# Two MLP layers by Strassen-like products: the order of the beginning, the order of the loads, and where matmul operands lie

## The chip, the core and the metric

One core of a Trainium2 chip runs the kernel. The metric is the device time in microseconds. The kernel before took 295.33 us, the median of three runs (295.11 to 295.46). In the profile, PE is TensorE's matmuls and PEld its weight loads, DVE is VectorE, ACT ScalarE, POOL GpSimd, SP SyncE; a q behind a name (SPq, ACTq) is the engine's queue of DMA issues.

## The reference

The input x has 2 batches of 1024 tokens with 256 features, all in float32. Layer 0 picks one of 64 weight matrices for each batch and adds its product to x. Layer 1 runs three two-layer MLPs with 1024 hidden features on the result: one of five experts, picked for each batch, and two shared ones. Their sum, weighted by a gate that the first token decides, is added again.

```python
x = x + einsum('bsd,bdh->bsh', x, W[cat_ids]) + b[cat_ids][:, None, :]
s0 = relu(x @ swi[0]) @ swo[0]
s1 = relu(x @ swi[1]) @ swo[1]
eo = relu(x @ wi[type_label]) @ wo[type_label]
gate_in = concatenate([eo[:, 0], s0[:, 0], s1[:, 0]])
w = softmax(relu(gate_in @ g1) @ g2)
x = x + eo * w[0] + s0 * w[1] + s1 * w[2]
```

## The kernel before

Tokens are cut into four tiles of 512: (batch, half). Two tiles make a pair, and an MLP of one kind is applied to a pair in one pass; `PASSES` lists six passes of (kind, pair). The expert differs between the batches, so its two passes come first. A pass has four groups of 256 hidden features, so there are N = 24 groups j.

**Precision.** Each operand of a matmul is split in two float32r parts, hi and lo, and a product is three matmuls of 128x128 weights with 512 moving columns: hi with hi, hi with lo, lo with hi (`three`). ScalarE casts the hi part; VectorE or GpSimd subtracts it from the raw value for the lo part. So weights `staged` become `m_hi` and `m_lo`, the tokens `x1` become `part_hi` and `part_lo`, sums of tokens `t_raw` become `t_hi` and `t_lo`, hidden values become `h_hi` and `h_lo`, and for layer 0 `x` and `w_raw` become `x_hi`, `x_lo`, `w_hi`, `w_lo`.

**Group.** Groups 0 and 1 (`DIRECT` = 2) compute their hidden values with eight plain block products, in four `direct(j, i)` of two products each: 24 matmuls a group. Groups 2 to 23 need seven block products by sums of tokens and of weights (`product(j, n)`), 21 matmuls. Each group has eight outputs (`output(j, u)`), 24 matmuls that add into `acc`. In the main loop the outputs of group j - 1 are put between the products of group j. Layer 0 takes 48 matmuls. Together these are 48 + 48 + 462 + 576 = 1134 matmuls of 512 columns; the gate has ten small ones.

**Order on TensorE** (L699 to L750): 18 warm-up products (36 passes), layer 0 of batch 0 and of batch 1, group 0's direct products, group 1's with the outputs of group 0 between them, then the main loop.

**Loads.** ScalarE's queue issues x of batch 0 in four parts, loads the expert's number into a register and issues groups 0 and 1 (L336 to L339). SP issues the layer-0 weights and bias of batch 0, x of batch 1, the layer-0 weights of batch 1 and, as GpSimd frees one of the two `staged` buffers, the later groups (L198 to L215). An address that depends on an input needs a register load ahead of the issue (`value_load`).

**Other engines.** Each has one list of instructions, worked off in order. ScalarE's first casts are at L340 to L356, GpSimd's first splits at L270 to L279: x and w of batch 1, then the weights of groups 0 and 1, then the sums of tokens of pair 0 (`pair_sums`). VectorE's are at L491 to L514; `make_x1` adds a layer-0 result and the bias to x1.

**Layout.** The tensors lie one behind the other, each at a multiple of 32 bytes in a partition. `x1` to `g1_sb` begin at 128 modulo 512 (their sizes are multiples of 512). `ones` and the small tensors about it move the place on by 320, so `x_hi`, `x_lo`, `w_raw`, `w_hi`, `w_lo`, `y`, `h_hi` and `h_lo` begin at 448 modulo 512. `y` and part of `h_hi` take over the room of the layer-0 tensors. All steps within the tensors are multiples of 512 bytes.

Of the kernel before, what the change touches and what calls it, by code (L numbers as in the profile page):

```python
# [5 lines left out]
P = 128  # L6
# [12 lines left out]
WARMUP = 18  # L19
# [4 lines left out]
RAW_A21, RAW_WO, RAW_A11, RAW_A12, RAW_A22, RAW_S = 0, 128, 640, 768, 896, 1024  # L24
# [11 lines left out]
N = len(PASSES) * GROUPS  # L36

# [6 lines left out]
def build(nc, x_t, cat_w, cat_b, mlp_w, mlp_ids, cat_ids, g1, g2, out_t):  # L44
# [8 lines left out]
    with ExitStack() as ctx:  # L53
# [17 lines left out]
        m_lo = sb("m_lo", [P, SLOTS, SPLIT], F32R)  # L71
        kept = sb("kept", [P, 3, TOK])
# [12 lines left out]
        mix = sb("mix", [P, B, 3])  # L85


        with ExitStack() as early:
            x_hi = sb("x_hi", [P, B, HALVES, DC, TOK], F32R, early)
            x_lo = sb("x_lo", [P, B, HALVES, DC, TOK], F32R, early)  # L90
            w_raw = sb("w_raw", [P, B, DC * D], F32, early)
            w_hi = sb("w_hi", [P, B, DC * D], F32R, early)
            w_lo = sb("w_lo", [P, B, DC * D], F32R, early)
        y = sb("y", [P, KEPT, 2, DC * TOK])
        h_hi = sb("h_hi", [P, 2, 4, TOK], F32R)
        h_lo = sb("h_lo", [P, 2, 4, TOK], F32R)
# [10 lines left out]
        w_loaded = [sem(f"w_loaded{b}") for b in range(B)]  # L107
        bias_loaded = sem("bias_loaded")
        staged_loaded = [sem(f"staged_loaded{i}") for i in range(2)]
        g_loaded = sem("g_loaded")  # L110
# [56 lines left out]
        def load_x(eng, b):  # L167
            for t in range(HALVES):
                for d in range(DC):
                    eng.dma_start(x1_part(b, t, d), x_t[b][:, d, t * TOK:(t + 1) * TOK]).then_inc(x_loaded[b][t][d], 16)  # L170
# [623 lines left out]
```

## Time and profile before

| | |
|---|---|
| median of three runs | 295.33 us |
| time of the profiled execution | 292.34 us |
| its span, first to last instruction | 290.3 us |
| PE busy | 273.7 us (94%), 1180 matmuls |
| PEld, DVE, ACT, POOL busy | 220.7, 162.2, 147.9, 165.1 us |
| mean granted TensorE clock | 0.992 of full speed |
| first matmul behind the warm-up | 10.34 us from the span's start |
| first product of group 2 | 49.45 us |

The busy time of PE is modelled (matmuls overlap), so the spacing of their starts tells more than the share. Times in the rows below count from the span's start.

### The profile page before, as it was taken

The numbers are of one execution on the slowest core, as the hardware profiler recorded it, in microseconds if no ns is written. First come the engines' busy times: TensorE is split into PE (matmuls) and PEld (weight loads), VectorE is DVE, ScalarE is ACT, GpSimd is POOL, SyncE is SP. The second block draws the span as 40 slices with busy tenths as digits, with TensorE's granted clock in tenths as the row PEclk, the third lists the DMA queues.
The fourth block names the chain that finished last, engine by engine and source line by source line (L and its number), as shares of the span: only waits on it lengthen the run. The fifth ranks groups of instructions, "written<-read, shape, count | busy, mean of one in ns | idle before, by whom it ended". The sixth has DMA issues, their size and how long they took to land.

```text
span 290.3 us, 3470 instructions
## 1 busy us (share of the span) xinstructions
PE 273.7 (94%) x1180; PEld 220.7 (76%) x1180; DVE 162.2 (56%) x234; ACT 147.9 (51%) x254; POOL 165.1 (57%) x173
## 2 busy tenths in 40 slices
PE   8569497999999999999999999999999999999994
PEld 8348375777888888888888888888888888888883
DVE  3587215795456435545544465552664457775673
ACT  0561326575666564656564555455645456546320
POOL 0473474999995894992794374265257157344000
PEclk9999979999999999999999999999999999999998
DMA  6802050122022202201202220220220120200007
GB/s 197 309 0 75 0 181 0 72 76 72 2 72 72 75 0 72 72 11 65 72 2 72 72 72 2 72 72 2 75 72 20 52 75 0 72 0 2 1 6 284
DMA packets 6609, 18.31 MB, mean 63 GB/s; under 512 B 1088, under 2 KB 1088, under 8 KB 6592
## 3 DMA queue, kind: packets, MB, share of 16 engines
q1 hardware_dynamic: 5728, 16.00, 16.3%
q10 hardware_dynamic: 864, 2.10, 2.1%
q8 instruction: 9, 0.15, 0.2%
q14 instruction: 8, 0.07, 0.1%
HBM read 16.00 MB, written 2.10 MB: 62 GB/s over the span
## 4 chain that ended last, share of the span: by engine, by line
PE 83%; POOL 8%; SPq 3%; ACT 2%; issue 1%; DMA 1%; DVE 1%; POOLq 0%
PE acc L579 42%; PE chain L579 21%; PE right L579 11%; PE left L579 6%; POOL m_lo L229 3%; SPq L194 2%; POOL t_raw L229 2%; PE acc L596 2%; DMA bias<-cat_b 1%; PE corner L579 1%; POOL staged L229 1%; POOL x_lo L229 1%; SPq L170 1%; POOL staged L238 1%; ACT m_hi L296 1%
## 5 line engine op out<-in xcount | busy, mean ns | idle before, releaser
L229 POOL TENSOR_TENSOR m_lo<-staged,m_hi 128x896 fp32r<-128x896 f32 (+2 forms) x48 | 82.2, 1721 | 82.5 <-ACT m_hi L296 80.9
L579 PE MATMUL acc<-h_hi,m_hi 128*128 128x512 f32 x192 | 76.1, 396 | 0.0
L579 PE MATMUL acc<-h_hi,m_lo 128*128 128x512 f32 x192 | 75.8, 395 | 0.0
L579 PE MATMUL acc<-h_lo,m_hi 128*128 128x512 f32 x192 | 75.6, 394 | 0.0
L315 ACT COPY kept<-chain 128x512 f32<-128x512 f32 x66 | 38.8, 587 | 54.3 <-PE chain L579 54.3
L579 PEld LDWEIGHTS acc<-h_hi,m_lo 128*128 128x128 f32 x192 | 36.3, 189 | 8.6
L579 PEld LDWEIGHTS acc<-h_lo,m_hi 128*128 128x128 f32 x192 | 36.2, 189 | 8.4
L579 PEld LDWEIGHTS acc<-h_hi,m_hi 128*128 128x128 f32 x192 | 36.2, 188 | 7.7
L414 DVE SCALAR_TENSOR_TENSOR h_lo<-left,h_hi 128x512 fp32r<-128x512 f32 x24 | 16.6, 692 | 36.0 <-ACT h_hi L327 36.0
L229 POOL TENSOR_TENSOR staged<-staged 128x128 f32<-128x128 f32 x66 | 30.5, 477 | 1.7
L419 DVE TENSOR_TENSOR left<-left,kept 128x512 f32<-128x512 f32 x22 | 15.3, 696 | 26.5 <-PE left L579 26.5
L414 DVE SCALAR_TENSOR_TENSOR h_lo<-corner,h_hi 128x512 fp32r<-128x512 f32 x24 | 16.6, 692 | 19.4 <-ACT h_hi L327 19.4
L579 PE MATMUL chain<-t_hi,m_hi 128*128 128x512 f32 x66 | 26.7, 405 | 0.2 <-ACT kept L315 0.2
L419 DVE TENSOR_TENSOR corner<-right,kept 128x512 f32<-128x512 f32 x22 | 15.4, 699 | 20.1 <-ACT kept L315 20.1
L327 ACT ACTIVATE h_hi<-corner 128x512 fp32r<-128x512 f32 x24 | 14.4, 598 | 23.4 <-DVE corner L419 19.7
L579 PE MATMUL chain<-t_hi,m_lo 128*128 128x512 f32 x66 | 26.1, 396 | 0.0
L579 PE MATMUL chain<-t_lo,m_hi 128*128 128x512 f32 x66 | 25.8, 391 | 0.0
L327 ACT ACTIVATE h_hi<-right 128x512 fp32r<-128x512 f32 x24 | 14.4, 599 | 22.0 <-DVE right L419 19.1
L296 ACT CAST m_hi<-staged 128x896 fp32r<-128x896 f32 x24 | 22.6, 942 | 0.0
L327 ACT ACTIVATE h_hi<-left 128x512 fp32r<-128x512 f32 x24 | 14.4, 602 | 12.9 <-PE left L579 10.6
L414 DVE SCALAR_TENSOR_TENSOR h_lo<-right,h_hi 128x512 fp32r<-128x512 f32 x24 | 16.6, 692 | 5.6 <-ACT h_hi L327 2.7
L414 DVE SCALAR_TENSOR_TENSOR h_lo<-chain,h_hi 128x512 fp32r<-128x512 f32 x24 | 16.3, 681 | 2.8 <-ACT h_hi L327 2.8
(95 smaller groups left out, 441.8 us busy)
## 6 DMA issues: line engine op xcount, KB each, us to landing
staged<-mlp_w SPq DMA_DIRECT2D x22, 512.0 KB, 3.3
x<-x_t ACTq DMA_DIRECT2D x4, 256.0 KB, 4.3
x<-x_t SPq DMA_DIRECT2D x4, 256.0 KB, 6.0
staged<-mlp_w ACTq DMA_DIRECT2D x2, 512.0 KB, 6.5
out_t<-x SPq DMA_DIRECT2D x2, 512.0 KB, 3.3
out_t<-x SPq DMA_DIRECT2D x4, 256.0 KB, 2.9
g_sb<-g SPq DMA_DIRECT2D x1, 768.0 KB, 4.8
w_raw<-cat_w SPq DMA_DIRECT2D x2, 256.0 KB, 4.4
```

The lines of the kernel that those rows point to most:

```text
L170: eng.dma_start(x1_part(b, t, d), x_t[b][:, d, t * TOK:(t + 1) * TOK]).then_inc(x_loaded[b][t][d], 16)
L194: cat = sp.value_load(cat_ids[0:1, b:b + 1], min_val=0, max_val=CATS - 1)
L229: return nc.gpsimd.tensor_tensor(out, a, b, ALU.subtract)
L238: nc.gpsimd.tensor_tensor(s1, a21, a22, ALU.add).then_inc(sums_ready, 1)
L296: nc.scalar.copy(m_hi[:, j % SLOTS, 0:PLAIN], staged[:, j % 2, RAW_WO:RAW_S]).then_inc(m_hi_ready, 1)
L315: nc.scalar.copy(kept[:, n, :], chain[:]).then_inc(kept_ready, 1)
L327: nc.scalar.activation(h_hi[:, j % 2, i, :], hidden[i][:], ACT.Relu).then_inc(h_hi_ready, 1)
L414: nc.vector.scalar_tensor_tensor(out=h_lo[:, j % 2, i, :], in0=hidden[i][:], scalar=0.0, in1=h_hi[:, j % 2, i, :].bitcast(F32), op0=ALU.ma ...
L419: nc.vector.tensor_tensor(out[:], product[:], kept[:, n, :], ALU.add).then_inc(hidden_ready, 1)
L579: last = nc.tensor.matmul(out[:], half[:, slot, at:at + P], moving, start=(start and n == 0), stop=(stop and n == 2), skip_group_check=True)
L596: last = nc.tensor.matmul(acc[t][d][:], w[:, b, at:at + P], x_part(x, b, t, i), start=(n == 0), stop=(n == len(passes) - 1))
```

## The change

Five things change together.

1. TensorE runs layer 0 of batch 0, the direct products of groups 0 and 1, layer 0 of batch 1, the outputs of group 0, then the main loop. Within layer 0 the lo part of the weights of a half comes directly behind its hi part. The warm-up has 16 products instead of 18.
2. Layer-0 weights are loaded, cast and split in two halves each. The first two groups' weights are loaded, cast and split in two parts: the 512 columns of the first layer (A11 to A21), then the 512 of the second (WO). For this A21 moves behind A22 in the input, and the direct groups read it there.
3. All group loads are issued on SP: layer 0 of batch 0, groups 0 and 1, x of batch 1, layer 0 of batch 1, then the later groups. g1 and g2 wait for the end of layer 0. ScalarE issues only x of batch 0, with a small Relu between the halves.
4. ScalarE, VectorE and GpSimd work in the order that follows from this. VectorE splits the layer-0 weights of batch 1 and half of its x; GpSimd the other half.
5. `w_raw`, `w_hi`, `w_lo` lie behind `m_lo` and share their room with `kept` and `g1_sb`; `h_hi` and `h_lo` lie ahead of `x_hi`, and `table` (32 bytes as laid out) and an unused `fill` of 160 bytes are put ahead of them. All matmul operands then begin at 128 modulo 512.

```diff
-WARMUP = 18
+WARMUP = 16
...
-RAW_A21, RAW_WO, RAW_A11, RAW_A12, RAW_A22, RAW_S = 0, 128, 640, 768, 896, 1024
+RAW_A21, RAW_S = 896, 1024
...
+PAD = 40
...
+        with ExitStack() as early:
+            w_raw = sb("w_raw", [P, B, DC * D], F32, early)
+            w_hi = sb("w_hi", [P, B, DC * D], F32R, early)
+            w_lo = sb("w_lo", [P, B, DC * D], F32R, early)
...
+        table = sb("table", [P, 1])
+        sb("fill", [P, PAD])
+        h_hi = sb("h_hi", [P, 2, 4, TOK], F32R)
+        h_lo = sb("h_lo", [P, 2, 4, TOK], F32R)
         with ExitStack() as early:
             x_hi = sb("x_hi", [P, B, HALVES, DC, TOK], F32R, early)
             x_lo = sb("x_lo", [P, B, HALVES, DC, TOK], F32R, early)
-            w_raw = sb("w_raw", [P, B, DC * D], F32, early)
-            w_hi = sb("w_hi", [P, B, DC * D], F32R, early)
-            w_lo = sb("w_lo", [P, B, DC * D], F32R, early)
         y = sb("y", [P, KEPT, 2, DC * TOK])
...
-            eng.dma_start(staged[:, j % 2, 0:RAW_S],
-                          mlp_w[bank, j % GROUPS:j % GROUPS + 1].rearrange("a k p n -> p (a k n)")
-                          ).then_inc(staged_loaded[j % 2], 16)
+            if j < DIRECT:
+                eng.dma_start(staged[:, j % 2, A11:RAW_S], group_weights(bank, j, slice(A11, RAW_S))).then_inc(staged_loaded[j % 2], 16)
+                eng.dma_start(staged[:, j % 2, WO:A11], group_weights(bank, j, slice(WO, A11))).then_inc(wo_loaded[j], 16)
+            else:
+                eng.dma_start(staged[:, j % 2, 0:RAW_S], group_weights(bank, j, slice(0, RAW_S))).then_inc(staged_loaded[j % 2], 16)
+        def nth(j, i):
+            return i + 1 if j < DIRECT else NTH[i]
+        def first_part(j):
+            return j + 1 if j < DIRECT else 2 * j + 1
+        def second_part(j):
+            return DIRECT + j + 1 if j < DIRECT else 2 * j + 2
...
-                sp.dma_start(w_raw[:, b, :], cat_w[bass.ds(cat, 1)].rearrange("a p d n -> p (a d n)")).then_inc(w_loaded[b], 16)
-                sp.dma_start(bias[:, b, :], cat_b[bass.ds(cat, 1)].rearrange("a p d -> p (a d)")).then_inc(bias_loaded, 16)
+                for d in range(DC):
+                    sp.dma_start(w_raw[:, b, d * D:(d + 1) * D], cat_w[bass.ds(cat, 1), :, d].rearrange("a p n -> p (a n)")
+                                 ).then_inc(w_loaded[b][d], 16)
+                sp.dma_start(bias[:, b, :], cat_b[bass.ds(cat, 1)].rearrange("a p d -> p (a d)")).then_inc(bias_loaded[b], 16)
             load_layer0(0)
-            load_x(sp, 1)
-            load_layer0(1)
             for q, (kind, _) in enumerate(PASSES):
                 if kind == 0:
                     mlp = sp.value_load(mlp_ids[0:1, q:q + 1], min_val=0, max_val=EXPERTS - 1)
...
                 else:
                     bank = slice(EXPERTS + kind - 1, EXPERTS + kind)
                 for j in range(q * GROUPS, (q + 1) * GROUPS):
-                    if j < 2:
-                        continue
-                    sp.wait_ge(m_split, 2 * (j - 1))
+                    if j >= 2:
+                        sp.wait_ge(m_split, second_part(j - 2))
                     load_group(sp, bank, j)
+                    if j == 1:
+                        for t in range(HALVES):
+                            load_x(sp, 1, t)
+                        load_layer0(1)
                 if q == 0:
+                    sp.wait_ge(layer0_done, B * HALVES * DC)
...
+            def split_first(j, second):
+                at, to = (WO, A11) if second else (A11, RAW_S)
+                pool.wait_ge(m_hi_ready, second_part(j) if second else first_part(j))
+                subtract(m_lo[:, j % SLOTS, at:to], staged[:, j % 2, at:to], m_hi[:, j % SLOTS, at:to].bitcast(F32)).then_inc(m_split, 1)
...
-            for t in range(HALVES):
...
+            split_first(0, False)
+            split_first(1, False)
+            for d in range(DC):
+                pool.wait_ge(x_hi_ready[1], d + 1)
+                subtract(x_part(x_lo, 1, 0, d), x1_part(1, 0, d), x_part(x_hi, 1, 0, d).bitcast(F32)).then_inc(x_split[1][0], 1)
+            split_first(0, True)
+            split_first(1, True)
             pool.wait_ge(x1_ready, 4)
             pair_sums(0)
-            for j in range(2, N):
+            for j in range(DIRECT, N):
...
+            def split_first_hi(j, second):
+                at, to = (WO, A11) if second else (A11, RAW_S)
+                if second:
+                    act.wait_ge(wo_loaded[j], 16)
+                else:
+                    act.wait_ge(staged_loaded[j % 2], 16)
+                nc.scalar.copy(m_hi[:, j % SLOTS, at:to], staged[:, j % 2, at:to]).then_inc(m_hi_ready, 1)
...
-            load_x(act, 0)
...
+            load_x(act, 0, 0)
+            act.wait_ge(ones_ready, 1)
+            nc.scalar.activation(table[:], ones[:, 0:1], ACT.Relu)
+            load_x(act, 0, 1)
+            for d in range(DC):
+                w_hi_of(0, d)
+            for d in range(DC):
+                x_hi_of(0, 1, d)
+            split_first_hi(0, False)
+            part_hi_of(0)
+            part_hi_of(1)
             act.wait_ge(x1_ready, 3)
             nc.scalar.copy(t_hi[:, 1, 0, :], x1_part(0, 1, 0)).then_inc(b12_hi_ready, 1)
             part_hi_of(2)
-
...
+            split_first_hi(1, False)
+            hidden_hi(0, 0)
+            x_hi_of(1, 0, 0)
+            hidden_hi(0, 1)
+            x_hi_of(1, 0, 1)
+            hidden_hi(0, 2)
+            split_first_hi(0, True)
+            hidden_hi(0, 3)
+            for d in range(DC):
+                w_hi_of(1, d)
+            split_first_hi(1, True)
+            for d in range(DC):
+                x_hi_of(1, 1, d)
+            for i in range(4):
+                hidden_hi(1, i)
+            for n in range(4):
+                t_hi_of(0, n)
+            split_hi(DIRECT)
+            split_hi_sums(DIRECT)
...
-            for t in range(HALVES):
...
+            for i in range(4):
+                hidden_lo(0, i)
+            for d in range(DC):
+                w_lo_of(1, d)
+            for d in range(DC):
+                x_lo_of(1, 1, d)
+            dve.wait_ge(bias_loaded[1], 16)
+            make_x1(1, 0, 0)
+            for i in range(4):
+                hidden_lo(1, i)
+            make_x1(1, 0, 1)
+            make_x1(1, 1, 0)
+            make_x1(1, 1, 1)
+            for i in range(4):
+                dve.wait_ge(t_hi_ready, i + 1)
+                subtract(t_lo[:, 0, i, :], t_raw[:, i, :], t_hi[:, 0, i, :].bitcast(F32)).then_inc(t_split, 1)
...
+                for i in range(DC):
                     at = i * D + d * P
-                    last = nc.tensor.matmul(acc[t][d][:], w[:, b, at:at + P], x_part(x, b, t, i),
-                                            start=(n == 0), stop=(n == len(passes) - 1))
+                    for n, (w, x) in enumerate(((w_hi, x_hi), (w_hi, x_lo), (w_lo, x_hi))):
+                        if t == d == n == 0:
+                            pe.wait_ge(w_hi_ready, b * DC + i + 1)
+                        if d == n == 0:
+                            pe.wait_ge(x_split[b][t], i + 1)
+                        if t == d == 0 and n == 2:
+                            pe.wait_ge(w_split[b], i + 1)
+                        if b and i == n == 0:
+                            pe.wait_ge(x1_ready, t * DC + d + 1)
+                        last = nc.tensor.matmul(acc[t][d][:], w[:, b, at:at + P], x_part(x, b, t, i),
+                                                start=(i == n == 0), stop=(i == DC - 1 and n == 2))
...
-            for b in range(B):
+            def layer0_of(b):
                 for t in range(HALVES):
                     for d in range(DC):
                         layer0(b, t, d)
-            for j in range(N):
...
+            layer0_of(0)
+            for j in range(DIRECT):
+                for i in range(4):
+                    direct(j, i)
+            layer0_of(1)
+            for u in range(8):
+                output(0, u)
+            for j in range(DIRECT, N):
                 product(j, 1)
```

## Rows read from the trace of the kernel before

**Rows 1.** TensorE's waits: waiter <- releaser: us in total, times, longest us.
```profile
PE left L579 <- POOL m_lo L229: 3.7, 1, 3.7
PE acc L596 <- ACT w_hi L344: 2.9, 1, 2.9
```
**Rows 2.** The chain of waits ahead of group 2: start us, us, what.
```profile
47.30 3.80 POOL m_lo L229 x2
```
**Rows 3.** TensorE in order of time, beginning: start us, us, line, operation, tiles, count.
```profile
1.06 6.40 PE L701 MATMUL left<-ones 128*128 128x128 f32 x36 [1.06 <-DVE ones L491]
10.34 0.50 PE L596 MATMUL acc<-x_hi,w_hi 128*128 128x512 f32 x1 [2.89 <-ACT w_hi L344]
...
26.71 0.39 PE L579 MATMUL left<-part_hi,m_lo 128*128 128x512 f32 x1
...
30.80 0.39 PE L579 MATMUL right<-part_hi,m_lo 128*128 128x512 f32 x1
...
36.96 0.63 PE L579 MATMUL acc<-h_lo,m_hi 128*128 128x512 f32 x1
...
38.24 0.63 PE L579 MATMUL corner<-t_lo,m_hi 128*128 128x512 f32 x1
...
49.45 0.50 PE L579 MATMUL chain<-part_hi,m_hi 128*128 128x512 f32 x1 [1.61 <-POOL m_lo L229]
```
**Rows 4.** Stretch table of TensorE: from:to, us, busy us (count), clock, DMA, GB/s.
```profile
49.45:286.50 237.05, 236.80 (x1024) 1.00 0.15 51
```
**Rows 5.** The chain of waits: one steady group, and the last 36 matmuls.
```profile
109.82 0.70 PE right L579 x3
...
120.23 0.70 PE right L579 x3
...
278.25 8.26 PE acc L579 x36
```
**Rows 6.** The chain of waits: the gate's first small matmuls.
```profile
223.66 0.78 PE left L737 x8
```
**Rows 7.** DMA issues of SP and ScalarE in order of time, beginning.
```profile
2.67 0.41 SPq L195 DMA_DIRECT2D w_raw<-cat_w  x1
...
3.65 1.96 SPq L170 DMA_DIRECT2D x<-x_t  x4
10.47 0.35 SPq L195 DMA_DIRECT2D w_raw<-cat_w  x1
...
0.75 1.84 ACTq L170 DMA_DIRECT2D x<-x_t  x4
6.45 0.86 ACTq L173 DMA_DIRECT2D staged<-mlp_w  x2
```
**Rows 8.** DMA issues by line: count, KB each, median us to landing.
```profile
w_raw<-cat_w SPq DMA_DIRECT2D x2, 256.0 KB, 4.4
out_t<-x SPq DMA_DIRECT2D x4, 256.0 KB, 2.9
```
**Rows 9.** ScalarE's groups by shape: count | busy us, mean ns | idle before.
```profile
L344 ACT CAST w_hi<-w_raw 128x512 fp32r<-128x512 f32 x1 | 0.6, 613 | 0.0
```
**Rows 10.** VectorE in order of time: one split without and one beside GpSimd's.
```profile
16.10 0.69 DVE L401 TENSOR_TENSOR part_lo<-x,part_hi 128x512 fp32r<-128x512 f32 x1
...
21.33 2.60 DVE L401 TENSOR_TENSOR part_lo<-x,part_hi 128x512 fp32r<-128x512 f32 x1
```
**Rows 11.** GpSimd's groups by shape: count | busy us, mean ns | idle before.
```profile
L229 POOL TENSOR_TENSOR m_lo<-staged,m_hi 128x896 fp32r<-128x896 f32 x24 | 52.4, 2181 | 80.9 <-ACT m_hi L296 80.9
L229 POOL TENSOR_TENSOR staged<-staged 128x128 f32<-128x128 f32 x66 | 30.5, 477 | 1.7
L229 POOL TENSOR_TENSOR m_lo<-staged,m_hi 128x512 fp32r<-128x512 f32 x22 | 28.9, 1313 | 1.7
...
L229 POOL TENSOR_TENSOR t_raw<-x 128x512 f32<-128x512 f32 x8 | 10.8, 1352 | 0.0
L229 POOL TENSOR_TENSOR x_lo<-x,x_hi 128x512 fp32r<-128x512 f32 x4 | 6.0, 1510 | 13.2 <-ACT x_hi L348 13.2
```

More of the change, by code:

```diff
@@ L106, in build @@
         x_loaded = [[[sem(f"x_loaded{b}{t}{d}") for d in range(DC)] for t in range(HALVES)] for b in range(B)]
-        w_loaded = [sem(f"w_loaded{b}") for b in range(B)]
-        bias_loaded = sem("bias_loaded")
+        w_loaded = [[sem(f"w_loaded{b}{d}") for d in range(DC)] for b in range(B)]
+        bias_loaded = [sem(f"bias_loaded{b}") for b in range(B)]
         staged_loaded = [sem(f"staged_loaded{i}") for i in range(2)]
+        wo_loaded = [sem(f"wo_loaded{i}") for i in range(DIRECT)]
         g_loaded = sem("g_loaded")
@@ L321, in hidden_hi @@
                 if j < DIRECT:
[L322 removed]
+                    act.wait_ge(direct_done, 4 * j + i + 1)
                 elif i == 1:
@@ L380, in _ @@
                         nc.scalar.copy(y_part(q, 0, d), acc[0][d][:]).then_inc(y_first, 1)
-                if j == 1:
-                    for n in range(4):
-                        t_hi_of(0, n)
                 if j == 2:
@@ new lines, in _ @@
+            for i in range(4):
+                hidden_lo(0, i)
+            for d in range(DC):
+                w_lo_of(1, d)
+            for d in range(DC):
+                x_lo_of(1, 1, d)
[9 more added lines that the diff above has]
+                subtract(t_lo[:, 0, i, :], t_raw[:, i, :], t_hi[:, 0, i, :].bitcast(F32)).then_inc(t_split, 1)
@@ new lines, in _ @@
+            for j in range(DIRECT, N):
+                q = (j - 1) // GROUPS - 1
+                dve.wait_ge(left_done, before(j, 1) + 1)
+                dve.wait_ge(kept_ready, before(j, 3) + 1)
+                add_kept(left, left, 0)
+                if j % GROUPS == 1 and q >= 0:
+                    for d in range(DC):
+                        if q < KEPT:
+                            dve.wait_ge(outputs_done, acc_done(q, 1, d))
+                            nc.vector.tensor_copy(y_part(q, 1, d), acc[1][d][:]).then_inc(y_second, 1)
+                        else:
+                            add_acc(q, 1, d)
+                hidden_lo(j, 0)
+                dve.wait_ge(right_done, before(j, 2) + 1)
+                dve.wait_ge(kept_ready, before(j, 3) + 3)
+                add_kept(corner, right, 2)
+                hidden_lo(j, 2)
+                if j == KEPT * GROUPS + GROUPS:
+                    add_acc(KEPT, 0, 0)
+                dve.wait_ge(right_done, before(j, 2) + 2)
+                add_kept(right, right, 1)
+                hidden_lo(j, 1)
+                if j == KEPT * GROUPS + GROUPS:
+                    add_acc(KEPT, 0, 1)
+                hidden_lo(j, 3)
@@ L684, in output @@
                 if d == 0:
-                    pe.wait_ge(h_split, 4 * j + NTH[i])
+                    pe.wait_ge(h_split, 4 * j + nth(j, i))
+                if u == 0 and j < DIRECT:
+                    pe.wait_ge(m_split, second_part(j))
                 if first:
@@ L705, in _ @@
                         layer0(b, t, d)
-            for j in range(N):
-                if j < DIRECT:
-                    direct(j, 0)
-                    output(j - 1, 0)
-                    direct(j, 2)
-                    output(j - 1, 1)
-                    output(j - 1, 2)
-                    direct(j, 1)
-                    output(j - 1, 3)
-                    output(j - 1, 4)
-                    direct(j, 3)
-                    output(j - 1, 5)
-                    output(j - 1, 6)
-                    output(j - 1, 7)
-                    continue
+            layer0_of(0)
[5 more added lines that the diff above has]
+                output(0, u)
+            for j in range(DIRECT, N):
                 product(j, 1)
```

191 lines of the change are left out of this document (57 added, 134 removed).

## The prediction

> **What bounds the kernel now.** I read the waits of TensorE first: it idles little, and what it waits for is the beginning. The longest single wait is 3.7 us for a weight split of GpSimd (m_lo), the next 2.9 us for the layer-0 weights at the start [rows 1]. The chain of waits says the same of the last stall: two m_lo splits of GpSimd, 3.80 us together, stand directly ahead of the first product of group 2 [rows 2]. Then TensorE's instructions in order of time: warm-up from 1.06 to 7.46, first layer-0 matmul at 10.34, first product of group 2 at 49.45 [rows 3]. By then 120 of the 1134 long matmuls are done (48 of layer 0, 48 direct ones, 24 outputs). At the best interval of the trace, 0.227 us, they need 27.3 us; the stretch from 10.34 took 39.1, so 11.8 us of it are lost, and the wait for the start comes on top. From 49.45 to the last matmul at 286.50 TensorE is busy for 236.80 of 237.05 us [rows 4]: there only the interval between matmuls can give anything. That interval has three values. The direct matmuls of group 0 run at (30.80 - 26.71) / 18 = 0.2272 us [rows 3]; a steady group of 45 (21 of products, 24 of outputs) takes 120.23 - 109.82 = 10.41 us, so 0.2313; the last 36, all outputs, take 8.26, so 0.2294 [rows 5].
>
> **Part 1: the place of the operands.** In the kernel before, the tensors lie one behind the other; m_hi, m_lo, part and t begin at 128 bytes modulo 512, and behind the ten small tensors x, w and h begin at 448. So direct matmuls have both operands at one place, outputs have weights at 128 and moving data at 448, and a steady group changes between the two kinds eight times. The three intervals sort in this way: one place 0.2272, always two places 0.2294, mixed 0.2313. After, `table` (32 bytes as laid out) and the fill (160) move x and h by 192 to 640, which is 128 modulo 512, and w now lies behind m_lo, also at 128. Every matmul is then of the first kind. I take 0.2267 for all of them (0.2272 read off rounded starts, and the direct stretch begins with a few that are still settling). Bounds: 0.2313, if the place isn't the cause, and no gain beyond 0.2267, since no stretch shows less. From the first product of group 2 on there are 1024 matmuls, ten of them the small ones of the gate [rows 4]; those cost 0.78 for eight [rows 6], 0.9 for ten, and 0.2 with restarts. So 1014 x 0.2267 = 229.9, + 1.1, + 0.2 for settling after the gate, + 0.2 for the last to end = 231.4 instead of 237.05: 5.7 us gained.
>
> The Trainium skill speaks against this part (SBUF — State Buffer, section "SBUF: two separate sides"): within the engines only the port pair that VectorE and GpSimd share causes contention, and TensorE waits on nobody there. By that rule a new place buys nothing; the rows above speak against it, and the rival below carries it.
>
> **Part 2: the first matmul.** Removed: two warm-up matmuls, four passes of some 0.11 us, so the warm-up ends at 7.0. The layer-0 weights are loaded and split in halves, and the table load of ScalarE moves ahead of all casts. The weights' DMA is issued at 2.67 [rows 7] and lands after 4.4 us (median of two) [rows 8], at 7.1; the first half can be there earlier. A cast of half a 128x512 tile costs at most its 0.62 [rows 9]. The second half of x of batch 0 is now issued behind the table load, so it takes less from the weights. Bounds for the first matmul: 7.0 (warm-up) and 8.0; I take 7.3. Layer 0 of batch 0 needs 24 x 0.23 = 5.5, to 12.8.
>
> **Part 3: the first direct group.** What ends last here is a new chain on SP. The expert's number is now loaded into SP's register behind the layer-0 issues: SP got so far at 3.65, and with one issue more it does at 4.05. A register load cost at most 2.67 us at the start, 10.47 - 5.61 = 4.86 on SP behind the x loads, and 6.45 - 2.59 = 3.86 on ScalarE behind four x loads [rows 7]. The last is nearest (as much queued ahead, the same number read): group 0's load is issued at 7.9 (6.7 to 8.9). Its first part, 256 KB, takes as long as the 256 KB of an output, 2.9 [rows 8] (to 4.4): 10.8. ScalarE waits for it, and behind that wait stand its two casts of part, so these can't run earlier: cast 0.62 to 11.4, the two of part to 12.5. VectorE's two part_lo cost 0.69 each alone, and up to 2.60 beside a GpSimd split [rows 10]; GpSimd's m_lo of 1.31 [rows 11] runs from 11.4 to 12.75 and holds the first back: 13.45 and 14.1. So the first direct matmul comes at 14.1, after an idle time of 1.3 us (bounds 12.8 and 16.5).
>
> From there four VectorE operations in a row (two x1, t_lo, part_lo) of about 0.69 end at 16.95; TensorE comes to the third direct product at 14.1 + 12 x 0.2267 = 16.8, so 0.3 is lost with the restart. The 48 direct matmuls end at 14.1 + 10.9 + 0.3 = 25.3, layer 0 of batch 1 at 30.75, the outputs of group 0 at 36.2; with settling, the first product of group 2 at 36.3. Against 49.45 that is 13.15 us.
>
> **What hides beside it.** The other loads (three parts of groups 0 and 1, x and weights of batch 1) now stand on SP behind group 0's. Four group issues and four x issues of about 0.45 end near 11.6; another register load of 4.86 brings batch 1's weights to 16.5, landed by 21; TensorE asks for them at 25.3. Without that cover each microsecond counts in full from 25 on. GpSimd: m_lo of group 1 ends at 18.2 (ScalarE casts it after part 2, at 16.85); then two x_lo at 1.51, two splits at 1.31, four t_raw at 1.35, four sums at 0.48, m_lo 2.18 and 1.31 [rows 11]: 21.2, 23.8, 29.2, 31.2, 33.4, 34.7. TensorE asks at 36.3 and, for the last, nine matmuls later at 38.3, so 3 us are spare. With 3.80 for the last two, the worst that the trace has [rows 2], it is still in time; what GpSimd loses beyond 3 us counts in full. The load of group 2 waits for GpSimd's third split (22.5) and is there before 27. The wait for g1 behind layer 0 stands on SP ahead of group 4's load, which waits longer anyway. Late next is VectorE: batch 1's first x1 ends at 27.5, four h_lo and the second x1 at 0.69 each bring it to 31.0, and the second output of group 0 asks for that at 31.4.
>
> **Sum.** Span 290.3 - 13.15 - 5.7 = 271.4; the profiled execution took 292.34, so 273.4 for one after. The median of the runs is 295.33, 3.0 above the profiled one; I take the same 18.9 off: 276.4 us.
>
> **Rivals.** *The place buys nothing* (0.17). The interval stays at 0.2313, because something else in the mixed order sets it, such as the change of PSUM bank or the waits between products. For: the products of a steady group have both operands at one place and are still slow. Against: direct products change banks and wait too, at 0.2272. Then 1014 x 0.0046 = 4.7 us come back: 281.1. This is where the skill's rule named above would lead.
>
> *The beginning stalls longer* (0.20). One mechanism: ScalarE's queue is blocked by the wait for group 0's weights, with part's casts behind it. With a register load of 4.86 and a landing of 4.4 the weights come at 13.3 instead of 10.8; VectorE's splits then meet GpSimd's at up to 2.60. That is 2.5 to 4 us: 279 to 280.5. For: SP's own register load was the slowest. Against: at 4.05 fewer loads are queued than at 5.61.
>
> *Slower than before* (0.03). The idle time ahead of the first direct group grows until the granted clock falls to its half level, 1.2 GHz, as it fell after the 3.7 us wait; there the interval was (38.24 - 36.96) / 3 = 0.427 [rows 3], 0.2 us more each. To use up 18.9 us, 95 of the 96 matmuls ahead of group 2's outputs would have to run at it. Before, eight did. An idle time of 1.3 us instead of 3.7 speaks against it; that the beginning is still short of loads speaks for it.
>
> *The change does half of what it says* (0.05): the place counts, but products and outputs in turn still disturb each other, and the interval stays at the 0.2294 of the outputs alone. That is 1014 x 0.0027 = 2.7 us back: 279.1.
>
> **Chances and range.** My forecast has 0.55. Its own range is 274.5 to 278.5 (the start 7.0 to 8.0, the direct group 12.8 to 15.5). Reaching to the cases of 279 to 281.1 and a little of both together, the range is 273.0 to 283.0. Faster by over 0.2% 0.95; within 0.2%, which is about what a measurement of this kernel can tell from no change, 0.02; slower 0.03.
>
> **What would show it.** Right: first layer-0 matmul at 7 to 8; first direct one at 12.8 to 15.5, released by VectorE's part_lo, with ScalarE's m_hi cast and the DMA of group 0 ahead of it; group 2's first product near 36; 45 matmuls in 10.2 us in the middle of the span and no idle time behind 36. Wrong: a steady group still at 10.4 (place); the third direct product, batch 1's layer 0 or group 2 waiting for GpSimd by over 1 us (my count of its queue); a granted clock at half before 36; an idle time in the steady part that the slower matmuls had covered.

## The result, and the profile after

The changed kernel takes 271.9 us, the median of ten runs (271.54 to 272.01), beside 295.22 us for the kernel before in the same rounds: a ratio of 0.921, interval [0.919, 0.924]. The forecast was 276.4 us with a range of 273.0 to 283.0. The sign was right, but the time lies 4.5 us below the forecast and 1.1 us outside the range. The profiled execution took 271.52 us, its span is 269.7.

TensorE's waits in the changed kernel (waiter, releaser: us in total, times, longest us) have shrunk to the one for `ones` at the very start; both waits of [rows 1] are gone:

```profile
PE left L757 <- DVE ones L546: 1.1, 1, 1.1
```

The page of the changed kernel, parts 1 and 2: busy us with share and count, then the granted clock in 40 slices. TensorE is busy for 98% of the span, and no slice shows a reduced clock:

```profile
PE 265.0 (98%) x1176; PEld 220.2 (82%) x1176; DVE 160.0 (59%) x239; ACT 148.4 (55%) x257; POOL 160.9 (60%) x170
...
PEclk9999999999999999999999999999999999999999
```

TensorE in order of time (start us, us, line, operation, tiles). The end of each matmul is modelled, so read the starts: the first long matmul is at 7.43 ([rows 3]: 10.34), the first direct one at 13.01, directly behind layer 0:

```profile
7.43 0.48 PE L655 MATMUL acc<-x_hi,w_hi 128*128 128x512 f32 x1
...
12.78 0.39 PE L655 MATMUL acc<-x_hi,w_lo 128*128 128x512 f32 x1
13.01 0.39 PE L638 MATMUL left<-part_hi,m_hi 128*128 128x512 f32 x1
```

From the warm-up to the last matmul, the chain of waits (start us, us, what) contains TensorE alone, in the new order: layer 0, direct products, layer 0 of batch 1, outputs. Two outputs at the same place of neighbouring groups give the length of a steady group, 237.53 - 227.33 = 10.20 us ([rows 5]: 10.41); the last 36 matmuls take 8.17 ([rows 5]: 8.26):

```profile
24.05 5.44 PE acc L655 x24
29.49 5.44 PE acc L638 x24
34.93 0.68 PE chain L638 x3
...
227.33 2.72 PE acc L638 x12
...
237.53 2.72 PE acc L638 x12
...
257.93 8.17 PE acc L638 x36
```

The table of stretches (a view that sums each engine's busy time between two moments), from group 2's first product to the last matmul (from:to, us, TensorE's busy us and count, those of weight loads, VectorE, ScalarE and GpSimd, clock, DMA share, GB/s). This is 231.36 us where [rows 4] shows 237.05:

```profile
34.77:266.13 231.36, 231.32 (x1025) 191.21 (x1023) 132.02 (x204) 129.75 (x223) 140.17 (x149) 1.00 0.15 52
```

So between the two profiled executions the span fell by 290.3 - 269.7 = 20.6 us: group 2 begins 14.7 earlier (49.45 to 34.77), the stretch behind it is 5.7 shorter (237.05 to 231.36), and the end behind the last matmul 0.2 shorter (3.8 to 3.6).

### The profile page after: what moved, and what is told of

It is laid out like the page before. It is cut to its first block, busy times and chain, and to the rows that moved or that the text cites. A ratio compares the mean times of both kernels' runs of the same rounds, so it can differ in the third digit from the quotient of the medians.

```text
span 269.7 us, 3474 instructions
## 1 busy us (share of the span) xinstructions
PE 265.0 (98%) x1176; PEld 220.2 (82%) x1176; DVE 160.0 (59%) x239; ACT 148.4 (55%) x257; POOL 160.9 (60%) x170
## 4 chain that ended last, share of the span: by engine, by line
PE 98%; DVE 0%; issue 0%
PE acc L638 48%; PE chain L638 23%; PE right L638 12%; PE left L638 7%; PE acc L655 4%; PE left L757 2%; PE corner L638 1%; PE left L786 0%; DVE x L533 0%; DVE ones L546 0%; PE left L792 0%
## 5 line engine op out<-in xcount | busy, mean ns | idle before, releaser
L257 POOL TENSOR_TENSOR m_lo<-staged,m_hi 128x512 fp32r<-128x512 f32 (+1 forms) x48 | 81.5, 1705 | 80.2 <-ACT m_hi L333 65.5
L638 PE MATMUL acc<-h_hi,m_hi 128*128 128x512 f32 x192 | 74.7, 389 | 0.0
L638 PE MATMUL acc<-h_hi,m_lo 128*128 128x512 f32 x192 | 74.7, 389 | 0.0
L638 PE MATMUL acc<-h_lo,m_hi 128*128 128x512 f32 x192 | 74.7, 389 | 0.0
L460 DVE SCALAR_TENSOR_TENSOR h_lo<-corner,h_hi 128x512 fp32r<-128x512 f32 x24 | 16.6, 691 | 16.5 <-ACT h_hi L369 16.5
L638 PE MATMUL chain<-t_hi,m_hi 128*128 128x512 f32 x66 | 25.9, 393 | 0.0
L333 ACT CAST m_hi<-staged 128x896 fp32r<-128x896 f32 x22 | 20.8, 944 | 0.0
L257 POOL TENSOR_TENSOR t_lo<-t_raw,t_hi 128x512 fp32r<-128x512 f32 x12 | 15.3, 1297 | 2.5 <-ACT t_hi L376 2.5
```

Source lines behind the costliest of these rows:

```text
L257: return nc.gpsimd.tensor_tensor(out, a, b, ALU.subtract)
L333: nc.scalar.copy(m_hi[:, j % SLOTS, 0:PLAIN], staged[:, j % 2, 0:PLAIN]).then_inc(m_hi_ready, 1)
L460: nc.vector.scalar_tensor_tensor(out=h_lo[:, j % 2, i, :], in0=hidden[i][:], scalar=0.0, in1=h_hi[:, j % 2, i, :].bitcast(F32), op0=ALU.ma ...
L638: last = nc.tensor.matmul(out[:], half[:, slot, at:at + P], moving, start=(start and n == 0), stop=(stop and n == 2), skip_group_check=True)
```

## Experiments: the place

**Undone alone.** The fill ahead of x, h and y is made longer, so that these tensors lie at 448 modulo 512 again; the weights stay at 128. All else is the changed kernel.

```diff
-PAD = 40
+PAD = 120
```

> The changed kernel with a longer fill (PAD 120 instead of 40), so that x, h and y begin at 448 modulo 512 again while m, part, t and w stay at 128. Nothing else differs. Theory 'place': the interval in the steady part returns to 0.2313 us (10.41 us for a group of 45), and some 1038 long matmuls with outputs among them cost 4.7 us more; layer 0 of both batches, now with two places, loses some 0.2 us: 276.5 to 277 us. Rival 'unbroken stream' (the interval is short because TensorE no longer stalls at the beginning, and the place does nothing): 10.20 us for a group and 271.9 us as the changed kernel.

Measured: 276.4 us (276.31 to 276.55), 4.5 more than the changed kernel. Nothing waits longer; every steady group is slower. The chain of waits of this kernel, at the same two outputs, with the two products behind the first, and the last 36:

```profile
231.48 2.75 PE acc L638 x12
234.23 0.70 PE chain L638 x3
234.93 0.69 PE left L638 x3
...
241.89 2.75 PE acc L638 x12
...
262.72 8.26 PE acc L638 x36
```

A group takes 10.41 us and the last 36 take 8.26, which are the values of [rows 5]. So the longer interval of before was the place, not the order of the work or the stalls in the beginning. The stretch from group 2's first product to the last matmul, which takes 231.36 us in the changed kernel, takes 235.93 here (columns as above):

```profile
35.05:270.98 235.93, 235.92 (x1025) 191.33 (x1023) 133.74 (x203) 129.72 (x223) 140.07 (x149) 1.00 0.15 51
```

**Done alone.** A tensor of 192 bytes in the kernel before, and nothing else:

```diff
+        sb("fill", [P, 48])
```

> The kernel before with a fill of 192 bytes ahead of x_hi, so that x, w, y and h begin at 128 modulo 512 as m, part and t do; its order and loads are untouched. Theory 'place': a steady group falls from 10.41 to 10.20 us, 1038 matmuls gain 4.7 us each 0.0045, and the stalls of the beginning stay: 295.2 - 4.8 = 290.4 us. Rival 'unbroken stream': no change, 295.2 us, because the stalls of the beginning are all still there.

Measured: 288.89 us beside 293.4, a ratio of 0.981 [0.973, 0.989]: 4.5 us less by the medians, 5.6 by the ratio. The last 36 outputs take 8.17 in its chain of waits, where [rows 5] has 8.26; the group shown spans 10.22:

```profile
234.43 2.74 PE acc L580 x12
...
244.65 2.72 PE acc L580 x12
...
275.25 8.17 PE acc L580 x36
```

Here the stretch from group 2's first product to the last matmul takes 232.78 us, where [rows 4] has 237.05. So the place alone shortens it by 4.3 us in this direction and by 4.6 (235.93 - 231.36) in the other, and the other 1.1 to 1.4 of the 5.7 have another cause. The kernel before loses them in short waits and restarts between 49.45 and 68.2 us, the longest of which is this one, where the matmul ahead starts at 66.44:

```profile
67.08 0.50 PE L579 MATMUL chain<-t_hi,m_hi 128*128 128x512 f32 x1 [0.25 <-ACT kept L315]
```

With the place back they don't appear, with the place alone moved they do: they belong to the old beginning.

**Which distance counts.** Five more fills in the changed kernel, which shift x, h and y against all that lies ahead of the fill, the weights among it, by 32, 64, 128, 256 and 512 bytes:

```diff
-PAD = 40
+PAD = 48    # 32 bytes; 56: 64; 72: 128; 104: 256; 168: 512
```

512 bytes: 

> The changed kernel with its fill longer by 512 bytes (PAD 168): every address behind it moves, the places modulo 512 don't. Theory 'place modulo 512': no change, 271.9 us and 10.20 us for a group. Rival 'address itself' (any move of h against m changes the interval, for instance through a larger unit than 512): a group away from 10.20 us, up to the 10.41 of the kernel before, which gives up to 276.7 us.

32 bytes: 

> The changed kernel with 32 bytes more of fill (PAD 48): x, h and y begin at 160 modulo 512, the rest at 128. Theory 'any difference': a steady group takes 10.41 us as with the difference of 320 bytes, 276.4 us. Rival 'by distance' (the loss grows with the difference): a group between 10.20 and 10.25 us, 272 to 273 us. Rival 'coarse unit' (only some address bits above 32 count): 10.20 us, 271.9 us.

64 bytes: 

> As the run before with 64 bytes more (PAD 56): x, h and y at 192 modulo 512. Theory 'any difference': 10.41 us for a steady group, 276.4 us. Rival 'by distance': 10.22 to 10.30 us, 272.3 to 274 us. Rival 'coarse unit': 10.20 us if the unit is over 64 bytes, 10.41 if it is 64 or less.

256 bytes: 

> As the run before with 256 bytes more (PAD 104): x, h and y at 384 modulo 512. Theory 'any difference': 10.41 us for a steady group, 276.4 us. Rival 'by distance': the worst of all, 10.41 us or more. Rival 'modulo 256': 10.20 us, 271.9 us; the unit would then be 256 bytes, not 512.

128 bytes: 

> The changed kernel with 128 bytes more of fill (PAD 72): x, h and y at 256 modulo 512, the rest at 128. 256 bytes more cost nothing, 64 cost 4.7 us. Theory 'modulo 128': 10.20 us for a steady group, 271.9 us. Theory 'modulo 256': 10.41 us or more, 276 us or more.

| shift, bytes | time, us | a steady group, us | last 36, us |
|---|---|---|---|
| 0 (changed kernel) | 271.9 | 10.20 | 8.17 |
| 32 | 277.98 (one run) | 10.46 | 8.42 |
| 64 | 276.6 (one run) | 10.41 | 8.26 |
| 128 | 275.95 (one run) | 10.38 | 8.41 |
| 256 | 271.86 (one run) | 10.20 | 8.17 |
| 320 (the place back) | 276.4 | 10.41 | 8.26 |
| 512 | 271.99 | 10.20 | 8.17 |

Two of the rows behind the table, the outputs of the chain of waits. With 128 bytes:

```profile
231.01 2.79 PE acc L638 x12
...
241.39 2.79 PE acc L638 x12
```

With 256 bytes:

```profile
237.87 2.72 PE acc L638 x12
...
258.27 8.17 PE acc L638 x36
```

A shift by 256 costs nothing, one by 128 costs 4 us, and 320, which is 64 modulo 256, gives the values of 64. So the unit is 256 bytes, not the 512 that the change's words and my prediction name. At any other distance tried, the interval in a steady group is 0.2307 to 0.2324 (group / 45).

A matmul's own two operands don't set its interval alone. In the beginning of the kernel with the place back, where each kind of work stands by itself, they seem to: 48 direct products, both operands at 128, take 0.2273 us each, and the 24 matmuls of layer 0 of batch 1, with x moved, 0.2296. It is the difference that counts there: in the kernel before, with w and x both at 448, layer 0 of batch 1 also runs at 0.2272 (18 matmuls from 21.48 to 25.57). The starts with the place back:

```profile
13.14 0.39 PE L638 MATMUL left<-part_hi,m_hi 128*128 128x512 f32 x1
...
24.05 0.40 PE L655 MATMUL acc<-x_hi,w_hi 128*128 128x512 f32 x1
...
29.56 0.39 PE L638 MATMUL acc<-h_hi,m_hi 128*128 128x512 f32 x1
```

But in its steady groups the products between the outputs, whose operands lie at 128 as well, take 0.70 and 0.69 for three (at 234.23 and 234.93 above), 0.232 each. That is more than the 0.2292 of the twelve outputs ahead of them (2.75 / 12). What carries the loss over to them, TensorE's own reads or other engines' work on h and y, no run separates, and why the distance matters was not tried.

## Experiments: the beginning

**The loads back.** x and the layer-0 weights of batch 1 are issued ahead of groups 0 and 1 again, as in the kernel before; the order on the engines stays new.

```diff
+            for t in range(HALVES):
+                load_x(sp, 1, t)
+            load_layer0(1)
...
-                    if j == 1:
-                        for t in range(HALVES):
-                            load_x(sp, 1, t)
-                        load_layer0(1)
```

> The changed kernel with x and the layer-0 weights of batch 1 issued on SP ahead of groups 0 and 1 again; nothing else differs. Theory 'the load of group 0 ends the wait of the direct products': SP issues it near 14 us instead of 6.5, it lands near 17, and with the casts and splits behind it the first direct product comes at 19 to 20 instead of 13.0: 6 to 7 us more, and up to 1.6 for the clock that falls behind such an idle time: 278 to 280.5 us. Rival 'covered' (batch 1's loads cost group 0 little, since all DMAs share the same engines): under 2 us more.

Measured: 279.55 us (279.06 to 279.83), 7.65 more. TensorE's longest wait in this kernel, then the cast of group 0's weights on ScalarE in order of time (in brackets the idle time before it and what ended that):

```profile
PE left L637 <- DVE part_lo L446: 4.5, 1, 4.5
```

```profile
15.27 0.62 ACT L325 CAST m_hi<-staged 128x512 fp32r<-128x512 f32 x1 [5.65 <-DMA staged<-mlp_w]
```

The weights come 6 us later than in the changed kernel (9.29, below), ScalarE stands before them, and the split that TensorE names is only the last link. The clock is at half from 17.3 to 24.1, in the page's 40 slices:

```profile
PEclk9977999999999999999999999999999999999999
```

This is the second rival's mechanism at full size: the new order pays only while group 0's weights come early.

**The register loaded twice** ahead of group 0's issue:

```diff
+                    if q == 0:
+                        sp.value_load(mlp_ids[0:1, 1:2], min_val=0, max_val=EXPERTS - 1)
```

> The changed kernel with one more register load on SP ahead of that of the expert's number; its value isn't used. It doubles the term that the prediction set at 3.86 us and that took 2.4 (from 4.16 to the issue at 6.54). Theory 'chain with slack': group 0's weights land 1.5 to 2.4 us later, at 10.8 to 11.7; ScalarE's casts of part, which wait behind, bring VectorE's second part_lo to 13.3 to 14.2 where it ended at 12.6, TensorE asks for it at 13.0: 0.3 to 1.2 us more, 272.2 to 273.1 us. Rival 'hidden': 271.9 us. Rival 'as predicted': 3.86 us and more, an idle time of over 2 us, over 274 us.

Measured: 272.65 us (272.6 to 273.04), 0.75 more than the changed kernel's 271.9, a figure from other rounds. SP's issue of group 0 in this kernel (start us, us), then TensorE's first direct matmul, its wait in brackets:

```profile
8.03 0.34 SPq L183 DMA_DIRECT2D staged<-mlp_w  x1
```

```profile
14.00 0.47 PE L640 MATMUL left<-part_hi,m_hi 128*128 128x512 f32 x1 [0.51 <-DVE part_lo L449]
```

The issue is 8.03 - 6.54 = 1.49 us later, of which TensorE feels 0.5 as a wait and the time 0.75. So the chain through SP is right, and it has some slack. At 8.03 the issue stands where the prediction had it (7.9), and the first direct matmul at 14.00 where it had 14.1.

**The start earlier.** Ten warm-up products instead of 16, and the second half of x issued behind the landing of the first:

```diff
-WARMUP = 16
+WARMUP = 10
...
+            act.wait_ge(x_loaded[0][0][0], 16)
```

> The changed kernel with the second half of batch 0's x issued on ScalarE when the first quarter has landed (3.9 us; the Relu did not hold it back, it went out at 1.70 beside the table load), and 10 warm-up products instead of 16. Theory 'the weights wait behind x': layer 0's weights land near 5.5 instead of 6.8 and the first long matmul comes at 5.6 to 6.2 instead of 7.43, some of them at the half clock; with up to 0.5 us lost at x's second half, 0.5 to 1.2 us less: 270.7 to 271.4 us. Rival 'the first direct product is bound elsewhere' (group 0's weights or VectorE's part_lo set it at 13.0): 271.9 us, with an idle time ahead of it instead.

Measured: 272.12 us (271.85 to 272.35), the changed kernel's time. The first long matmul comes at 5.67 instead of 7.43, but TensorE now waits for group 0, in this kernel's waits and in the chain ahead of the first direct product:

```profile
PE left L639 <- DVE part_lo L448: 1.1, 1, 1.1
```

```profile
7.36 2.72 DMA staged<-mlp_w
10.10 0.62 ACT m_hi L326
10.72 0.53 ACT part_hi L350
11.28 1.98 DVE part_lo L448 x2
```

The start alone gives nothing: the next limit, the chain from SP's register, lies close behind it. In part the edit moved that limit itself: group 0's load is issued at 7.36 here and at 6.54 in the changed kernel.

**The old order of the work with the new pieces.** The loads back as above, and on all engines layer 0 of both batches, then the direct groups, then outputs; halves, place and table load stay as changed.

```diff
             layer0_of(0)
+            layer0_of(1)
...
-            layer0_of(1)
```

> The kernel of the run before last but one (loads of batch 1 ahead of groups 0 and 1) with the order of the kernel before on TensorE too: layer 0 of both batches, then the direct products, then the outputs of group 0. The lists of ScalarE, VectorE and GpSimd follow that order, with the sums of pair 0 ahead of the second parts of groups 0 and 1. Splits in halves, place and table load stay as in the changed kernel. Theory 'feeding' (the gain of the beginning comes from operands that are ready in time, and any order does that TensorE's loads and splits keep up with): x and weights of batch 1 land by 12.4 as in the loads-back run, group 0 near 15.2, layer 0 of batch 1 runs from 13.0 to 18.5 and covers group 0's splits: idle time under 1.5 us, group 2 at 34.8 to 36.3, 272 to 273.5 us. Rival 'order' (layer 0 of batch 1 must stand behind the direct products): waits of over 4 us return, 276 us or more.

("The run before last but one" is the kernel with the loads back.) Measured: 273.61 us (273.57 to 273.71), 1.7 above the changed kernel and 5.9 below the loads back. TensorE's waits in this kernel:

```profile
PE acc L652 <- ACT w_hi L344: 1.9, 1, 1.9
...
PE chain L635 <- POOL m_lo L256: 0.3, 1, 0.3
```

Undoing the loads costs 7.65, undoing the loads and the order 1.7: the two edits are one. The new loads and the new order together bring 1.7 us over the old ones; the rest of the gain in the beginning belongs to what this kernel keeps, or to its lists. That is by subtraction; no run undid the halves alone.

**The kernel before with one list changed.** ScalarE casts group 1's weights ahead of group 0's hidden values:

```diff
+            split_hi(1)
+            split_hi_sums(1)
...
-                    split_hi(j + 1)
-                    split_hi_sums(j + 1)
+                    if j + 1 == DIRECT:
+                        split_hi(j + 1)
+                        split_hi_sums(j + 1)
```

> The kernel before with one move: ScalarE casts the weights of group 1 behind its last cast of part, ahead of the four hidden casts of group 0 instead of behind them. Loads, order of TensorE and place stay. Theory 'list': GpSimd has group 1's m_lo by 28 instead of 34.9, TensorE's wait of 3.7 us is gone and with it the half clock that followed in the profiled execution; GpSimd starts the sums of pair 0 some 7 us earlier; the waits for w of batch 1 and most of the 1.6 us ahead of group 2 stay: 3.5 to 5.5 us less than the kernel before, 288 to 290 us beside 293.4. Rival 'moved on': GpSimd or ScalarE then ends later elsewhere, and the wait ahead of group 2 grows by what was saved: under 1.5 us less.

Measured: 288.44 us (286.92 to 289.25) beside 293.3, a ratio of 0.982 [0.976, 0.987], 4.9 less. TensorE's waits in this kernel: the 3.7 us for group 1's m_lo [rows 1] is gone. The 4.4 is the wait at the start (2.9 in [rows 1]), and the 1.6 is the wait for group 2's m_lo, as long as in [rows 3].

```profile
PE acc L599 <- ACT w_hi L344: 4.4, 1, 4.4
PE chain L582 <- POOL m_lo L229: 1.6, 1, 1.6
```

ScalarE's cast of group 1's weights, same kernel:

```profile
21.05 0.93 ACT L296 CAST m_hi<-staged 128x896 fp32r<-128x896 f32 x1
```

In the kernel before the same cast was at 31.71, behind four hidden casts that themselves waited for TensorE, the last of them at 31.22:

```profile
31.22 0.60 ACT L327 ACTIVATE h_hi<-right 128x512 fp32r<-128x512 f32 x1 [0.76 <-PE right L579]
31.71 0.93 ACT L296 CAST m_hi<-staged 128x896 fp32r<-128x896 f32 x1
```

So the wait put down to GpSimd in [rows 1] was made by the order of ScalarE's list.

## Experiments: the kernel before's clock

**The longest wait filled** with 15 small products, so that TensorE isn't idle there:

```diff
+                if j == 1:
+                    pe.wait_ge(h_split, 1)
+                    for _ in range(15):
+                        nc.tensor.matmul(left[:, 0:P], ones[:], ones[:], start=True, stop=True)
```

> The kernel before with 15 small products (ones with ones into left, 128 columns, results unused) between the direct products of group 0 and those of group 1, which fill the 3.7 us in which TensorE waited for a split there. The split itself comes no earlier. In the profiled execution of before eight matmuls behind that wait ran at the half clock, 0.2 us each more. Theory 'clock': the granted clock no longer falls, and what the median of the runs (295.2) lies above the profiled execution (292.34) is time at the half clock that differs from run to run: the median falls to 290.5 to 291.5 us, and the runs lie within 1 us of each other instead of 3.6. Rival 'outside': the 3 us are spent outside the clock (loads, launch): 1.6 us less at most, 293.5 us, with the same spread.

Measured: 292.83 us (290.96 to 294.6) beside 293.4, a ratio of 0.997 [0.992, 1.001]: it doesn't tell. The wait fell to 0.4, but the clock was at half elsewhere in the beginning (10.0 to 16.8 and 23.65 to 27.07), behind the other waits.

**All waits of the beginning filled** in the same way, with 32 warm-up products and 3 to 15 small ones ahead of what waits:

```diff
-WARMUP = 18
+WARMUP = 32
...
+                        fill(6)
...
+                fill({(0, 1): 3, (1, 0): 5}.get((b, t), 0))
...
+                    fill(15)
...
+                    fill(7)
```

> The kernel before with small products (ones with ones into left, results unused) in every wait of the beginning: 14 more behind the warm-up, 3 ahead of the second half of batch 0, 5 ahead of layer 0 of batch 1, 6 ahead of its w_lo, 15 ahead of group 1's direct products, 7 ahead of group 2. No load, cast or split moves. Theory 'clock' (the runs of before lie 292.2 to 297.1 us apart because TensorE's idle times in the beginning let the granted clock fall in a different number of stretches): a mean granted clock of 0.997 or more in nearly all runs, a median near 291 us (290.3 less 1.6 at the half clock, plus 0.4 for products that outlast a wait, plus 2 around the span), all within 1 us. Rival 'loads' (the waits themselves differ in length): clock near 1, but the times still 3 us or more apart.

Measured: 291.55 us (290.97 to 292.66, ten runs) beside 293.92 (291.52 to 296.95, 17 runs), a ratio of 0.994 [0.990, 0.997]. The clock was 0.997 to 1.0 in every run, and the runs lie within 1.7 us, more than the 1 us expected, but a third of the 5.4 of the kernel before. In the 17 runs of the latter the time goes with the clock, though not strictly: 292.18 and 292.43 us at 0.994, 291.52 and 292.58 at 0.988, 293.01 to 293.39 at 0.985, 293.53 to 295.52 at 0.979 or 0.98, 295.31 to 296.95 at 0.974. So of the median before some 2 us (2.4 by the medians, 1.9 by the ratio) were work at half clock; the profiled execution, at 0.992 and 292.34 us, had little of that.

## Why the prediction was right and wrong

The miss of 4.5 us is the sum of 1.5 + 0.2 + 0.2 in the profile (273.4 forecast, 271.52 measured; the 0.2 are the end behind the last matmul and the time around the span, 1.82 instead of 2.04) and 2.6 in the last step, from the profile to the median.

- **Wrong: the last step, 2.6 us.** "I take the same 18.9 off" the median carried the 3.0 us between the median and the profiled execution of before over to the kernel after. There it is 0.4 (271.9 - 271.52). With the waits filled, the kernel before comes to 291.55 at full clock, some 2 us less, so that much is shown to belong to the waits in its beginning; for the runs behind 295.33 themselves no clock is on record. The change removes the waits, and the clock's time goes with them. The profile of before could have said so: its clock was 0.992, the stretch at half clock stood in [rows 3], and I priced it at eight matmuls of one execution although the runs shown lay 3 us above that execution.
- **Wrong: the size of the register load, and so the idle time ahead of the direct products, 1.5 us.** I took 3.86 us from the end of the bias issue to the issue of group 0. It took 2.43 (6.54 - 4.11); SP's issues in order of time, changed kernel:

```profile
2.65 0.94 SPq L219 DMA_DIRECT2D w_raw<-cat_w  x2
3.78 0.33 SPq L221 DMA_DIRECT2D bias<-cat_b  x1
6.54 0.34 SPq L183 DMA_DIRECT2D staged<-mlp_w  x1
...
14.40 0.88 SPq L219 DMA_DIRECT2D w_raw<-cat_w  x2
```

  The issue at 6.54 lies below my bounds of 6.7 to 8.9. The later register load, ahead of 14.40 and behind four group and four x issues that end at 10.35, took 4.05. My nearest row, four x loads ahead, was dearer: in the five profiled forms of the kernel before it is 3.2 to 5.0 on SP and 3.9 to 5.5 on ScalarE. Behind two layer-0 weights and a bias it is 1.9 to 3.0 in the changed kernel and its variants. So the kind of loads directly ahead goes with the price; why isn't shown. The rest of the chain was sized right: with the register loaded twice, the issue and the first direct matmul stand at 8.03 and 14.00, where the forecast had 7.9 and 14.1. The landing was right (9.29 - 6.54 = 2.75; forecast 2.9). ScalarE's casts and VectorE's splits that follow, same kernel:

```profile
9.29 0.62 ACT L326 CAST m_hi<-staged 128x512 fp32r<-128x512 f32 x1 [0.65 <-DMA staged<-mlp_w]
10.14 0.62 ACT L350 CAST part_hi<-x 128x512 fp32r<-128x512 f32 x1 [0.23 <-DVE x L451]
11.27 0.62 ACT L350 CAST part_hi<-x 128x512 fp32r<-128x512 f32 x1 [0.51 <-DVE x L451]
```

```profile
11.15 1.46 DVE L447 TENSOR_TENSOR part_lo<-x,part_hi 128x512 fp32r<-128x512 f32 x2
```

  The casts of part no longer wait for the weights but for layer 0's own result (the releaser is VectorE's x). The splits end at 12.61, and TensorE asks at 13.01. From there to group 2 it runs 34.77 - 13.01 = 21.76 us, 96 matmuls at 0.2267 without a break; the 0.3 that I put ahead of the third direct product didn't come either.
- **Right: the place.** 231.36 us against the 231.4 worked out, a group in 10.2. The rival "the place buys nothing" falls by both experiments: the interval in a steady group is 0.2267 us or 0.2307 to 0.2324, by the place of x, h and y alone. But the prediction put the whole 5.7 us to the place ("there only the interval between matmuls can give anything"), and 1.1 to 1.4 of it were the short waits and restarts of the old beginning. The sum came out all the same because it counts the new stretch up from its matmuls. The Trainium skill ("SBUF — State Buffer", section "SBUF: two separate sides") names the port pair that VectorE and GpSimd share as the only contention on the engines' side, with TensorE waiting for nobody; read as a rule that the place is free, it differs from these runs, and the measurement decides. Half of the effect, the fourth rival, falls too: it put a steady group at 0.2294 each, and 10.20 for 45 is 0.2267. It was right that products and outputs in turn disturb each other, but only while the places differ. Wrong in this part was the unit, 256 bytes and not 512, without consequence for the sum.
- **Right: the first matmul** at 7.43 (7.3), with layer 0 of batch 0 in 5.58 (5.5). In part that was luck. The warm-up, which was to end at 7.0, ran up to the first matmul, since its 32 passes took 6.61 us where 36 had taken 6.40; with 512 bytes of shift they took 5.28, and the weights ended the wait at 7.81. One reason given was wrong as well: the table load doesn't hold back the second half of x. ScalarE's queue issues it beside the table load:

```profile
1.64 1.28 ACT L381 ACT_TABLE_LOAD   x1 [1.64 <-PEq L835]
1.70 0.87 ACTq L175 DMA_DIRECT2D x<-x_t  x2
```

- **Right: GpSimd has time to spare.** Its last two splits of group 2 took 3.82 us, about the worst that I had allowed (3.80), and ended at 33.41 (forecast 34.7), before TensorE's 34.77:

```profile
29.59 3.82 POOL L257 TENSOR_TENSOR m_lo<-staged,m_hi 128x896 fp32r<-128x896 f32 x2
```

- **Right: the other covers.** Batch 1's weights are issued at 14.40 (16.5); VectorE's last x1 of batch 1 comes before the outputs ask for it, with no wait. The clock didn't fall, so the slower rival had nothing to start from; the experiment with the loads back, where the clock was at half for nearly 7 us, still took 279.55, far from 295.

## What to carry to other kernels

Before a saving read from one profiled execution is taken off a median, ask where the two differ: an execution that lies 1% below the others may have had less of just what the change removes. Give a register load a range as wide as the rows of several runs show, and look for its price on both sides. And where weights and moving data of the same matmuls lie in SBUF is worth two runs: here 192 bytes of padding in the kernel before were worth some 5 us.

## What the runs showed of the hardware

- The interval between these matmuls depends on how far the places of moving data and weights differ modulo 256 bytes: in a steady group it is 226.7 ns at a shift of 0, 256 or 512, and 230.7 to 232.4 at 32, 64, 128 and 320. Products with both operands at one place are slowed too while they stand between outputs whose operands differ (0.232 us), and not in 48 direct products by themselves (0.2273).
- Waits of 1.5 to 4.5 us can cost more than their length: in or behind some of them the clock stands at its half level, 1.2 GHz (in the profiled execution of before behind the wait of 3.7 us and not behind that of 2.9). How much of that a run gets differs: the kernel before spreads over 5.4 us in 17 runs, at mean clocks of 0.974 to 0.994, and the one after over 0.5.
- From the end of the issue ahead of a register load to the issue behind it, 1.9 to 3.0 us pass behind two layer-0 weights and a bias, and 3.2 to 5.5 behind four x loads, for one list by up to 1.8 us apart between executions; a second load of the same kind adds 1.5.
- Two edits that each look harmful when one is undone aren't additive: 7.65 us for the loads, 1.7 for the loads and the order together.
